# Two cross-attentions on eight cores: masked rows through ScalarE's queue, earlier spreads, and maxima rows written four times by ScalarE

**Profile.** The page is one execution under the profiler, slowest core; times in us unless marked ns, Lnnn a source line. Parts: engine busy times, 40 slices in busy tenths (PEclk is TensorE's granted clock), DMA queues, the critical chain, the costliest instruction groups (busy, mean ns, idle before and its releaser), DMA issues.

```text
span 89.8 us, 2129 instructions; the slowest of 8 cores (86.7 to 89.8 us)
## 1 busy us (share of the span) xinstructions
PE 76.3 (85%) x808; PEld 59.0 (66%) x808; DVE 54.7 (61%) x108; ACT 51.3 (57%) x115; POOL 58.7 (65%) x73
## 2 busy tenths in 40 slices
PE   5995399989969988999963999999999999999700
PEld 5844078965969926778743687558568887879600
DVE  0164608138985236966792535819999887796660
ACT  6008660899977555977960745648945565323420
POOL 7818200045499989999958999279999050758720
PEclk9999855699999999999996557999999999999998
DMA  2989998699969999549998970598000000000023
GB/s 27 205 225 282 283 350 297 198 255 242 244 144 213 289 246 347 214 90 194 225 220 177 168 167 7 111 237 182 10 0 7 0 0 7 0 0 0 0 117 117
DMA packets 7801, 13.68 MB, mean 152 GB/s; under 512 B 982, under 2 KB 3670, under 8 KB 7658
## 3 DMA queue, kind: packets, MB, share of 16 engines
q1 hardware_dynamic: 7648, 13.43, 58.8%
q10 hardware_dynamic: 144, 0.13, 0.4%
HBM read 9.31 MB, written 1.85 MB: 124 GB/s over the span
## 4 chain that ended last, share of the span: by engine, by line
PE 45%; DMA 15%; POOL 13%; DVE 10%; ACT 4%; issue 4%; SPq 3%; POOLq 1%; DVEq 0%; ACTq 0%
DMA wkv_sb<-in_wkv 9%; DMA qs<-qs 7%; PE st L594 6%; POOL qx L1019 5%; PE sn L542 4%; PE pv L618 4%; PE pv L485 4%; PE sn L546 4%; PE st L598 3%; PE st L595 3%; PE pr L495 3%; PE st L636 3%; POOL wol L353 3%; PE pr L651 3%; POOL kx L1019 2%
## 5 line engine op out<-in xcount | busy, mean ns | idle before, releaser
L887 ACT ACTIVATE wq_sb<-st 128x512 f32<-128x512 f32 x20 | 12.0, 598 | 11.1 <-PE st L598 6.0
L1204 DVE TENSOR_REDUCE m<-sn 128x8 f32<-128x512 f32 x16 | 10.5, 688 | 9.7 <-PE sn L546 9.7
L1019 POOL TENSOR_TENSOR qx<-qs,consts_sb 128x1024 fp32r<-128x1024 f32 x8 | 15.4, 1950 | 0.0
L1019 POOL TENSOR_TENSOR kx<-ks,consts_sb 128x512 fp32r<-128x512 f32 (+1 forms) x12 | 12.6, 1076 | 0.0
L594 PE MATMUL st<-qm1h,kb1h 128*128 128x256 f32 x32 | 9.8, 328 | 0.1
L542 PE MATMUL sn<-kb1h,qm1h 128*128 128x256 f32 x32 | 8.5, 353 | 0.4 <-DVE m L1204 0.3
L1026 POOL TENSOR_TENSOR qx<-xT_sb,qx 128x1024 fp32r<-128x1024 f32 x1 | 2.4, 2358 | 9.7 <-ACT qx L845 9.7
L595 PE MATMUL st<-qx,kx 128*128 128x256 f32 x32 | 8.2, 280 | 0.0
L594 PEld LDWEIGHTS st<-qm1h,kb1h 128*128 128x128 f32 x32 | 6.0, 188 | 2.8 <-issue 0.8
L546 PE MATMUL sn<-fold_sb,folds_sb 128*128 128x256 bf16 x32 | 7.3, 316 | 0.0
L807 ACT ACTIVATE qm1h<-q1h,consts_sb 128x256 fp32r<-128x256 f32 x16 | 7.1, 503 | 0.0
(11 more groups left out here) (208 smaller groups left out, 203.9 us busy)
## 6 DMA issues: line engine op xcount, KB each, us to landing
qs<-q_parts SPq DMA_DIRECT2D x6, 256.0 KB, 5.6
wq_sb<-in_wq SPq DMA_DIRECT2D x2, 512.0 KB, 7.4
wo_sb<-in_wo SPq DMA_DIRECT2D x1, 1024.0 KB, 8.7
cn_sb<-in_cn SPq DMA_DIRECT2D x2, 256.0 KB, 4.1
cT_sb<-in_cT SPq DMA_DIRECT2D x1, 512.0 KB, 7.0
wkv_sb<-in_wkv SPq DMA_DIRECT2D x1, 512.0 KB, 7.9
fold_sb<-in_fold SPq DMA_DIRECT2D x1, 512.0 KB, 7.0
xT_sb<-in_xT SPq DMA_DIRECT2D x1, 512.0 KB, 7.4
```

The lines of the kernel that those rows point to most:

```text
L887: f(pT[unit % RING], ST[unit % 2][:], ACT.Exp, scale=scale).then_inc(ac_ex, 1)
L1019: g.tensor_tensor(dst, src.unsqueeze(2).to_broadcast(shape), sel.unsqueeze(1).unsqueeze(3).to_broadcast(shape), ALU.mult).then_inc(done, 1)
L1204: v.tensor_reduce(m1[:, c // 4, (c % 4) * 8:(c % 4) * 8 + 8], SN[unit % 2][:].rearrange("p (m t) -> p m t", t=CH), AX_X, ALU.max).then_inc ...
```

**Timings so far.**

| what | value |
|---|---|
| median of two runs | 91.42 us (90.7 and 92.14) |
| the profiled execution's own time | 91.55 us |
| its span on the slowest core (core 5) | 89.8 us |
| spans of the 8 cores | 86.7 to 89.8 us |
| PE, PEld, DVE, ACT, POOL busy | 85, 66, 61, 57, 65% |
| DMA moved | 13.68 MB |

**Computes.**

```python
# layer 0: 32 query heads of 16, 8 key/value heads, LoRA (rank 16, factor 2) on q, k, v, o
q = (x @ Wq + 2 * (x @ Aq @ Bq)); k, v = (the same of ctx with Wk, Wv)   # k, v repeated for 4 heads
attn = softmax(q k^T / sqrt(16)); context = attn v
x = x + context @ Wo + 2 * (context @ Ao @ Bo)
# layer 1: features as the sequence axis (C = 64, T = 512), 8 heads of 8, chunks of 64 columns
q, k, v = split(ctx^T @ W_in^T + b_in)                # q, k, v all from ctx
scores = q k^T / sqrt(8) + where(mask > 0, 0, -1e9)   # inside each chunk
out = ((softmax(scores) v) @ W_out^T + b_out)^T * mask + x
return (out - mean) * rsqrt(var + 1e-5)
```

**Change tried.** The masked rows are stored and reloaded by ScalarE's DMA queue, and SyncE's waits for them go. The constant folds are loaded for 96 of 128 partitions. The four spreads of pair 0 are issued before Wq's second half and the query bias. The subtraction of Wq's second half goes from GpSimd to VectorE, and TensorE adds the first half's bias after two more chunks of maxima. The maxima rows of layer 0 are written four times by ScalarE, in two instructions, in place of once and a DMA that repeats them. Wo is loaded after the first spreads of pair 1, its high parts are copied later, and GpSimd does `cross1(1, 0)` ahead of `low_wo(0:2)`.

```diff
@@ SyncE
-            sp.dma_start(...masked_dram[j]..., masked_sb...).then_inc(st_km, 16)      # for both pairs
-            sp.dma_start(fold1_sb[:, :, 0:4]..., fold1).then_inc(ld_fold1, 16)
-            sp.dma_start(folds_sb[:], folds).then_inc(ld_fold, 16)
+            sp.dma_start(fold1_sb[0:MROWS, :, 0:4]..., fold1).then_inc(ld_fold1, 16)
+            sp.dma_start(folds_sb[:], folds).then_inc(ld_fold, 16)
+            sp.wait_ge(dv_mask, 2)
             sp.dma_start(xT_sb[:], xT).then_inc(ld_x, 16)
             load_wq(0)
-            sp.wait_ge(st_km, 16 * 2)
-            sp.wait_ge(dv_fold1, 1)
-            for j in range(PAIRS):
-                load_masked(j)
-            load_wq(1)
-            sp.dma_start(lora_b_sb[:, 2 * P:2 * P + H], ...).then_inc(ld_bq, 16)
             for high in (True, False):
                 for m in range(2):
                     spread_qk1(0, m, high)
+            load_wq(1)
+            sp.dma_start(lora_b_sb[:, 2 * P:2 * P + H], ...).then_inc(ld_bq, 16)
...
             sp.dma_start(cn_sb[:, 1], cn[P:2 * P]).then_inc(ld_cn[1], 16)
-            sp.dma_start(wo_sb[:], wo).then_inc(ld_wo, 16)
             stack(ks0...)
-            sp.dma_start(lora_b_sb[:, 2 * P + H:], ...).then_inc(ld_bo, 16)
...
             stack_q0(0)
+            sp.dma_start(lora_b_sb[:, 2 * P + H:], ...).then_inc(ld_bo, 16)
             spread_qk1(1, 0, True)
             spread_qk1(1, 1, True)
-            repeat_maxima0(0)
+            sp.dma_start(wo_sb[:], wo).then_inc(ld_wo, 16)
             spread_qk1(1, 0, False)
             spread_qk1(1, 1, False)
             stack_q0(1)
-            repeat_maxima0(1)
@@ TensorE
-            for half in range(2):
-                maxima1(0, 4 + 2 * half)
-                maxima1(0, 5 + 2 * half)
-                project_q0(half)
+            maxima1(0, 4); maxima1(0, 5); project_q0(0)
+            maxima1(0, 6); maxima1(0, 7); finish_q0(0)     # finish_q0: the bias products
+            project_q0(1); finish_q0(1)
@@ ScalarE
+            def store_masked(): ...      # waits dv_mask, 2 DMAs to masked_dram
+            def load_masked(): ...       # waits st_km, 2 DMAs to fold1_sb
             def copy_maxima0(j):
                 act.wait_ge(pe_mt, 3 + j)
-                f(qs0[SROWS:, 0, 2 * j:2 * j + 2]..., PR[j]..., ACT.Copy).then_inc(ac_mt, 1)
+                for a in range(0, 4, 2):
+                    f(qs0[SROWS:, a:a + 2, 2 * j:2 * j + 2]...,
+                      PR[j]....unsqueeze(1).to_broadcast([FROWS - SROWS, 2, UNITS0 * P]), ACT.Copy).then_inc(ac_mt, 1)
...
             f(rstd[:, 0:1], minus_half[:], ACT.Exp).then_inc(ac_table, 1)
+            store_masked()
...
             mask_q1(0, 0)
+            load_masked()
...
-                if c == 1:
+                if c == 6:
                     act.wait_ge(pe_sn, SN0_UNITS + UNITS0)
                     high_b(boh, bo_sb, ld_bo)
-                if c < 2:
-                    high_wo(c)
...
+                if u in (2, 3):
+                    high_wo(u - 2)
...
-                if 3 <= u < 5:
-                    high_wo(u - 1)
+                if 4 <= u < 6:
+                    high_wo(u - 2)
@@ GpSimd
             low_part_x()
-            low_wq(g, pool, 1, po_wql)
...
-            low_wo(slice(0, 2))
             cross1(1, 0)
+            low_wo(slice(0, 2))
@@ VectorE
             low_b(1, bql, bqh, bq_sb)
+            low_wq(v, dve, 1, dv_wql)
             max1(0, 6)
...
-            low_b(2, bol, boh, bo_sb)     # was ahead of max0(1, 0)
...
             mask_k1(1, 1, (0, 1))
+            low_b(2, bol, boh, bo_sb)
```

More of the change, by code:

```diff
@@ L62 @@
 FOLDS = F_IDENT + 1
+LROWS = MROWS + PAIRS * PARTS
 def build(nc, xT, xn, cT, cn, mask, wq, wkv, wo, lora_a, lora_b, w1, consts, folds, fold1, out):
@@ L204, in build @@
         ld_fold = sem("ld_fold")
-        ld_mT0 = pair_sems("ld_mT0")
         ld_fold1 = sem("ld_fold1")
@@ L288, in build @@
         po_xl = sem("po_xl")
-        po_wql = sem("po_wql")
         po_m1 = sem("po_m1")
@@ L361, in _ @@
         def _(sp):
[L362 to L374, removed]
             def load_wq(half):
@@ L409, in _ @@
             sp.dma_start(lora_b_sb[:, 0:2 * P], lora_b[:, 0:2 * P]).then_inc(ld_b, 16)
+            sp.dma_start(fold1_sb[0:MROWS, :, 0:4].rearrange("p a c n h t -> p a (c n h t)"), fold1).then_inc(ld_fold1, 16)
+            sp.dma_start(folds_sb[:], folds).then_inc(ld_fold, 16)
             sp.wait_ge(dv_mask, 2)
-            for j in range(PAIRS):
-                sp.dma_start(masked_dram[j].rearrange("a n k -> n a k"),
-                             masked_sb[2 * j:2 * j + 2].rearrange("p a c h t -> p (a c) (h t)")).then_inc(st_km, 16)
-            sp.dma_start(fold1_sb[:, :, 0:4].rearrange("p a c n h t -> p a (c n h t)"), fold1).then_inc(ld_fold1, 16)
-            sp.dma_start(folds_sb[:], folds).then_inc(ld_fold, 16)
             sp.dma_start(xT_sb[:], xT).then_inc(ld_x, 16)
             load_wq(0)
-            sp.wait_ge(st_km, 16 * 2)
-            sp.wait_ge(dv_fold1, 1)
-            for j in range(PAIRS):
-                load_masked(j)
-            load_wq(1)
-            sp.dma_start(lora_b_sb[:, 2 * P:2 * P + H], lora_b[:, 2 * P:2 * P + H]).then_inc(ld_bq, 16)
             for high in (True, False):
@@ L426, in _ @@
                     spread_qk1(0, m, high)
+            load_wq(1)
+            sp.dma_start(lora_b_sb[:, 2 * P:2 * P + H], lora_b[:, 2 * P:2 * P + H]).then_inc(ld_bq, 16)
             sp.wait_ge(ac_k0h, 1)
@@ L433, in _ @@
             sp.dma_start(cn_sb[:, 1], cn[P:2 * P]).then_inc(ld_cn[1], 16)
-            sp.dma_start(wo_sb[:], wo).then_inc(ld_wo, 16)
             stack(ks0[:].rearrange("p a b t -> p a (b t)"), k0_dram, slice(0, TOKENS), (0, 0, 1), st_k0, ld_k0)
-            sp.dma_start(lora_b_sb[:, 2 * P + H:], lora_b[:, 2 * P + H:]).then_inc(ld_bo, 16)
             sp.wait_ge(ac_q0h, 2)
@@ L441, in _ @@
             stack_q0(0)
+            sp.dma_start(lora_b_sb[:, 2 * P + H:], lora_b[:, 2 * P + H:]).then_inc(ld_bo, 16)
             spread_qk1(1, 0, True)
             spread_qk1(1, 1, True)
-            repeat_maxima0(0)
+            sp.dma_start(wo_sb[:], wo).then_inc(ld_wo, 16)
             spread_qk1(1, 0, False)
@@ L511, in project_q0 @@
                         mm(o, wqh[:, r, k * P:(k + 1) * P], xl[:, k, :], start=False, stop=False)
-                pe.wait_ge(*((po_wql, 1) if half else (dv_wql, 1)))
+                pe.wait_ge(dv_wql, half + 1)
                 for r, o in parts:
@@ L515, in project_q0, with finish_q0 @@
                         mm(o, wql[:, r, k * P:(k + 1) * P], xh[:, k, :], start=False, stop=False)
+            def finish_q0(half):
+                bank = (PV[1], ST[1])[half]
                 pe.wait_ge(dv_low, 1)
                 pe.wait_ge(dv_bl, 1)
-                for r, o in parts:
+                for r, o in [(2 * half + i, bank[:, i * TOKENS:(i + 1) * TOKENS]) for i in range(2)]:
                     mm(o, bqh[:, r * P:(r + 1) * P], low_x[:], start=False, stop=False)
@@ L532, in maxima1 @@
                     pe.wait_ge(ld_fold, 16)
+                    pe.wait_ge(ld_fold1, 16)
+                    pe.wait_ge(dv_fold1, 1)
                 if c % 4 == 0:
@@ L545, in maxima1 @@
                 for hp in range(2):
-                    last = mm(SN[unit % 2][:, hp * 256:(hp + 1) * 256], negc_sb[j],
-                              fold1_sb[:, 0, c].rearrange("p n h t -> p (n h t)"), start=False, stop=(hp == 1))
+                    last = mm(SN[unit % 2][:, hp * 256:(hp + 1) * 256], negc_sb[j][0:LROWS],
+                              fold1_sb[0:LROWS, 0, c].rearrange("p n h t -> p (n h t)"), start=False, stop=(hp == 1))
                 last.then_inc(pe_sn, 1)
@@ L582, in scores1 @@
                 if c == 0:
-                    pe.wait_ge(ac_mt, 4 * j + 2)
+                    pe.wait_ge(ac_mt, 6 * j + 2)
                     if j == 0:
@@ L598, in scores1 @@
                         last = mm(bank[:, n * 256 + hp * P:n * 256 + (hp + 1) * P],
-                                  fold1_sb[:, hp, c, n].rearrange("p h t -> p (h t)"),
-                                  mT1[:, j, c // 4, :], start=False, stop=(n == 1 and hp == 1))
+                                  fold1_sb[0:LROWS, hp, c, n].rearrange("p h t -> p (h t)"),
+                                  mT1[0:LROWS, j, c // 4, :], start=False, stop=(n == 1 and hp == 1))
                 last.then_inc(pe_st, 1)
@@ L625, in scores0 @@
                 if u == 0:
-                    pe.wait_ge(ac_mt, 3 + j)
-                    pe.wait_ge(ld_mT0[j], 16)
+                    pe.wait_ge(ac_mt, (4, 6)[j])
                     pe.wait_ge(po_fold0, 4)
@@ L644, in values0 @@
                 if j == 0:
-                    pe.wait_ge(ac_mt, 3 + b)
+                    pe.wait_ge(ac_mt, (4, 6)[b])
                 else:
@@ L690, in outputs1 @@
                 if j == 0:
-                    pe.wait_ge(ac_mt, 6)
+                    pe.wait_ge(ac_mt, 8)
```

(41 more changed lines are left out.)

**Effect.** Change in run time: +12.1%.

The changed kernel takes 103.63 us (median of 11 runs, 102.07 to 105.95) against 91.89 us before (median of 10). Some executions of every kernel are longer because some of their cores run slower, so kernels are compared by the others alone, here and in every experiment: by the median of those the changed kernel takes 102.36 us (3 runs) and the kernel before 91.3 us. The ratio is 1.121 with a 95% interval of 1.111 to 1.130: slower by 12%, far above the range that was forecast.

The account below looks back on a forecast made before the run. Two places were taken to hold the chain of waits before the end stage. Gains of 1.2, 1.2 and 0.5 us less 0.5 us lost gave 2.4 us, from 91.42 to 89.0 us, range 87.0 to 91.2 us.

Parts of the forecast that it names:

- ScalarE's later copies of Wo: Later ScalarE queue: 1.5 us for second maxima rows plus two more Wo copies, about 0.6 us each; counted 0.5 us lost.
- GpSimd's subtraction to VectorE and the earlier spreads: First place: GpSimd no longer last, so the transpose of the maxima starts near 32.7 us, not 33.86; 1.2 us gained.
- slip by 1 to 2 us behind the spreads: Wq's second half lands behind 512 KB of spreads, 1 to 2 us later than 22.41 us.
- The maxima rows written four times: Second place: 2.1 us of ScalarE writes replace 0.59 us and a DMA; of TensorE's 2.24 us idle, 1.2 us gained.
- The clock: PE's granted clock, 0.5 to 0.6 behind the gap until 48.58 us, falls less after a shorter gap; 0.5 us gained.
- The strongest case for slower: Wq's second half slips 4 us, delaying ScalarE's masks and q0h: 93.4 us; slower by over 2% was given 0.09.

**Why the prediction was wrong.**

The forecast was 89.0 us, 2.4 us faster; the kernel took 103.63 us. By the runs fit for comparison it took 102.36 us against 91.3 us before, a loss of 11.0 us. The main cause is that two changes in how DMAs are issued, for which the forecast's sum had no term, made small, needed transfers late: the masked rows' round trip through DRAM moved to ScalarE's queue while SyncE's waits for it went, and Wo was loaded late. Undoing them took off 5.0 us (masked rows back in SyncE's queue, 97.38 us) and 3.0 us (Wo loaded early again, 99.33 us). With both undone the kernel took 91.34 us in the one run that can be compared, as long as the kernel before (91.28 us), and 92.8 to 94.04 us in three others.

**The masked rows: left out of the sum.** The forecast never priced the masked rows' move to ScalarE's queue. Before, SyncE stored the mask's rows in its own sequence, waited for the store and for the folds' copy, issued the reload at 14.4 us, and only then issued Wq's second half and the spreads; TensorE's first maxima product started at 18.2 us (median core). That wait looked like a mere delay of SyncE. It also kept 1 MB of other loads behind the two 24 KB reloads. In the changed kernel SyncE waits no more, and the reload, issued by ScalarE at 15.7 us, lands at 24 us. With only this move made in the old kernel and SyncE's waits kept, the first product started at 18.5 us and the time was 91.9 us, against 91.8 us before; with the waits dropped it started at 21.6 us and the time was 94.6 us. So the second queue by itself cost nothing that these runs show, and dropping the waits cost 2.7 us even in the old order. In the changed order the masked rows cost 5.0 us; what makes it more there was not separated. ScalarE moreover takes its work in order and stood 5.93 us for the store before it could copy low_c, at 16.3 us in place of 10.3 us on the median core; but with SyncE's waits kept it stood 5.52 us too, and no time was lost.

**Wo: only its copies were priced.** The forecast counted ScalarE's later copies of Wo, with the second maxima rows, at 0.5 us lost and did not ask where the load would run. The DMA row shows it: before, Wo's 1,024 KB were issued at 24.5 us and landed 8.7 us later; in the changed kernel the engines run empty (0 GB/s from 30.6 to 38.2 us), and Wo is issued at 49.5 us, ahead of the low spreads and q0 parts of pair 1. GpSimd waited 4.46 us and TensorE 4.43 us for those. With Wo early again GpSimd's wait was 1.02 us and the time 3.0 us less; of the 6.5 us by which the stretch up to pair 1's transpose had grown (17.39 us against 10.90), half came back.

**GpSimd's subtraction to VectorE and the earlier spreads: the gain was at most the forecast one, and did not reach the end.** Forecast: the transpose of pair 0's maxima 1.2 us earlier. With the masked rows back on SyncE's queue it came at 32.89 us on the median core against 34.01 us before, 1.1 us earlier; with Wo early too, at 33.58 us, 0.4 us earlier; in the changed kernel as it stood, at 38.95 us. The forecast let Wq's second half slip by 1 to 2 us behind the spreads and feared 4 us. With the masked rows back it slipped by 1.5 us on the median core (24.06 against 22.55 us), 0.2 us more with Wo early too; on the slowest core of that last kernel ScalarE waited 3.02 us for it. In the changed kernel as it stood ScalarE copied it 6.3 us late (28.88 us).

**The maxima rows written four times: gain too high, cost too low.** Forecast: of 2.24 us of waiting 1.2 us saved. Those 2.24 us were the slowest core's; on three of the eight cores TensorE had waited only 0.56 to 0.86 us for the rows. Alone, this gained 0.7 us up to the product that needs the rows and then lost 1.2 us in the stretch behind: ScalarE's longer write made TensorE's next products late, and GpSimd, waiting for them, came 0.7 us later to the work that ends in pair 1's row splitting. The time was 92.4 us against 91.8 us, a ratio of 1.012 (0.998 to 1.026). The two writes took 1.93 us in place of 0.59 us, as estimated (2.1 us). The forecast's 0.5 us of loss for the whole later queue was too small; with both transfers put right, the stretch up to pair 1's transpose still took 13.15 us in place of 10.90 us, GpSimd's low part of Wo standing ahead of its row splitting.

**The clock: the low stretch moved instead of going.** The forecast counted 0.5 us for a shorter gap at 48 us, behind which the granted clock had been 0.5 to 0.6. With the gap gone, it was 1.00 from 51 to 61 us in the changed kernel, but 0.51 from 66 to 76 us on the slowest core, behind the new 4.43 us gap. The wait for the masked rows cost clock too: from 24 to 33 us the eight cores of the changed kernel had 0.50 to 0.82, where before, and with the masked rows back on SyncE's queue, all had 1.00. Even with the four-times writes alone nothing was kept: from 46 to 57 us all eight cores had 1.00, where before four had 0.66 to 0.88 in the first 5 us of it; but from 57 to 66 us six of them had 0.81, where before all had 1.00.

The strongest case for slower, 93.4 us, rested on one DMA, Wq's second half. That TensorE could wait for the masked rows was neither in it nor in the range of 87.0 to 91.2 us.

What stays open: whether the rest of the change costs anything in total. With both transfers put right the comparable run took 91.34 us against 91.28 us before, three others 92.8 to 94.04 us. The profile of the one at 94.04 us shows the late Wo copies and `low_wo` ahead of the row splitting, and on the slowest core the wait for Wq's second half; neither was undone alone. And why a small transfer on a second queue gets no turn for 5 us was measured, not explained.

**What to carry to other kernels.**

When a wait is taken out of the engine that issues the loads, ask what it held back: write down, for every transfer behind it, what will stand in the DMA engines when the next small, urgent transfer is issued. A load moved "later, where it is needed" must be laid over the DMA row of the page first; moved out of an idle stretch into a full one, it delays whatever is issued behind it. And a DMA that waits on a semaphore, put into the program of a compute engine, holds back the work behind it: ScalarE stood 5.93 us for 16 KB, although no run showed that this alone cost time. Parts that move different transfers should be measured one by one: here many edits went in at once, and the two that cost 8 to 11 us hid whether the others gained anything.

**What the runs showed of the hardware.**

A second issuing queue gave small transfers no way round a full first one. The DMA view of the changed kernel's slowest core, for 16 to 21 us, right after ScalarE's queue (q10) had been given the reload at 15.70 us, has packets of SyncE's queue (q1) alone (queue: packets, MB, share of 16 engines):

```profile
DMA packets 825, 1.19 MB, mean 238 GB/s; under 512 B 124, under 2 KB 366, under 8 KB 825
...
q1 hardware_dynamic: 825, 1.19, 106.6%
```

and for 21 to 24.1 us the reload's 12 packets:

```profile
q1 hardware_dynamic: 472, 0.54, 97.8%
q10 hardware_dynamic: 12, 0.05, 10.1%
```

The Trainium skill, "DMA: Bandwidth & Descriptors", section "Queues, rings and completion order", says that each DMA engine takes turns between the queues it has work for, a packet at a time. If the reload had been before the engines at 15.7 us, it would by that rule have moved soon after; here 1.19 MB of the other queue went first. On the eight cores the first packet of the reload came 4.5 to 5.6 us after its issue. In the kernel before, with the same rows on ScalarE's queue and SyncE's waits kept, it came 0.9 to 1.9 us after, so the wait went with the other queue's load and not with the second queue as such. Whether the reload had reached the engines in the meantime, no run shows. The same page's section "Issuing engines are not separate DMA queues" says that all issuers end on the same 16 engines; with that, the trace agrees, both queues sharing one full set.

Smaller: the store, too, was slower on the second queue. Issued at 5.9 us either way, it released its reload at 12.3 and 12.7 us from SyncE's queue on the slowest cores of two kernels, and at 14.8 to 16.0 us from ScalarE's on those of four. ScalarE's copy of 24x1024 elements took 1.00 us, of 128x1024 1.05 us: its time went by the elements of a partition, not by the partitions.
